# Second image's router on VectorE and GpSimd: counting who is ahead, with exponentials made from tanh

## The edit

For the second image alone: Pool makes the residual sum `h2` and the doubled features `xd2`. ScalarE gives tanh(x/2), from which VectorE makes exp(x) = (1 + tanh)/(1 - tanh). The top 2 are found by counting: Pool subtracts every pair of an expert's logits (8 x 8 a token, `ahead`), VectorE compares and sums, and an expert with fewer than 2 ahead of it is kept (a constant settles ties). Pool adds across experts and makes the weights. The second image's `yield`s, which place the steps between the blocks, are set anew. The constants grow by 64 columns.

```diff
@@ -74,6 +74,7 @@
 MOST_ODDS = 1e30
 LR, WD, MAX_ALR, EPS_ADAM = 0.001, 0.01, 0.1, 1e-8
 EPS_LN, EPS_RMS, EPS_TOP = 1e-5, 1e-6, 1e-9
+TOP, LEAST_FLOAT = 2, 1.2e-38
 NEG, LOWEST = -1e30, -3e38
 Q_ROWS = 128
 
@@ -95,7 +96,8 @@
 C_LOW64 = C_DEN + 128
 C_MAXROW = C_LOW64 + 1
 C_RANK = C_MAXROW + NH
-C_ALL = C_RANK + NT * NE
+C_BEAT = C_RANK + NT * NE
+C_ALL = C_BEAT + NE * NE
 
 
 F_KV, F_W1, F_W1T, F_KT, F_COLS = 0, 2 * D, 3 * D, 4 * D, 6 * D
@@ -131,6 +133,7 @@
         c[64 + h, C_MAXROW + h] = -1
     c[:, C_RANK:C_RANK + NT * NE] = np.tile(np.arange(NE, 0, -1), NT)
     c[:, C_HALF:C_HALF + NT] = -0.5
+    c[:, C_BEAT:C_ALL] = (np.tril(np.zeros((NE, NE)), -1) + np.triu(np.full((NE, NE), LEAST_FLOAT), 1) + np.eye(NE)).reshape(-1)
     c[:64, C_MEAN:C_MEAN + 64] = 1 / D
     c[64:, C_MEAN + 64:C_MEAN + 128] = 1 / D
     for half in range(2):
@@ buffers @@
+        minus = sb("minus", [TP, NT])
+        ahead = sb("ahead", [TP, NT, NE, NE])
@@ -594,7 +602,7 @@
 
             setting = Steps(pool, S["pool_set"])
             first_settings = [(mean_w[:], 1.0 / D), (eps_ln[:], EPS_LN)]
-            settings = [(ln_bias[:, 0:1], EPS_RMS * EPS_LN), (ln_bias[:, 1:2], EPS_LN), (x_rows[:, :, D:D + 1], 1.0)]
+            settings = [(minus[:], -1.0), (ln_bias[:, 0:1], EPS_RMS * EPS_LN), (ln_bias[:, 1:2], EPS_LN), (x_rows[:, :, D:D + 1], 1.0)]
             for i in range(OWN):
                 settings += [(v1[i][:], 0.0), (mx[i][:], 0.0), (kx[i][64:, :, :].bitcast(F32), 1.0),
                              (v1[i][:, :, :, HD:HD + 1], 1.0)]
@@ -680,10 +688,45 @@
             def after(i):
 
                 yield
+                if i:
+                    pool.wait_ge(S["wo_used"], OWN)
+                    nc.gpsimd.tensor_tensor(h2[i][:], h2[i][:], x2[i][:], ALU.add).then_inc(S["rest_ready"], 1)
                 rstd(st2, S["var_post"], S["rstd_post"], i + 1)
                 yield
+                if i:
+                    nc.gpsimd.tensor_tensor(xd2[:], x2[i][:].unsqueeze(2).broadcast_to([TP, NT, 2, D]),
+                                            st2[:, 3, :].unsqueeze(2).unsqueeze(3).broadcast_to([TP, NT, 2, D]),
+                                            ALU.mult).then_inc(S["xd2_ready"], 1)
+                yield
 
             def route(i):
+
+                if not i:
+                    yield
+                    return
+                for _ in range(POOL_ROUTE):
+                    yield
+                link, G = setting.link, nc.gpsimd
+                rs = lambda k: rt[:, k, :, :]
+
+                def across(k, src):
+
+                    link(G.tensor_tensor(rt[:, 6, :, 0:4], src[:, :, 0:4], src[:, :, 4:8], ALU.add))
+                    link(G.tensor_tensor(rt[:, 6, :, 4:6], rt[:, 6, :, 0:2], rt[:, 6, :, 2:4], ALU.add))
+                    link(G.tensor_tensor(st2[:, k, :], rt[:, 6, :, 4], rt[:, 6, :, 5], ALU.add))
+
+                pool.wait_ge(S["logit_read"], OWN)
+                G.tensor_tensor(ahead[:], rs(0).unsqueeze(2).broadcast_to([TP, NT, NE, NE]),
+                                rs(0).unsqueeze(3).broadcast_to([TP, NT, NE, NE]), ALU.subtract).then_inc(S["ahead_ready"], 1)
+                pool.wait_ge(S["odds_r"], 1)
+                across(1, rs(1))
+                link(G.tensor_scalar(st2[:, 1, :], st2[:, 1, :], EPS_TOP, None, ALU.mult))
+                pool.wait_ge(S["chosen"], 1)
+                across(6, rs(5))
+                link(G.tensor_tensor(st2[:, 6, :], st2[:, 6, :], st2[:, 1, :], ALU.add))
+                link(G.tensor_tensor(st2[:, 6, :], st2[:, 6, :], minus[:], ALU.pow))
+                pool.wait_ge(S["wt_ps"], 2)
+                G.tensor_tensor(wt[:], rs(5), st2[:, 6, :].unsqueeze(2).broadcast_to([TP, NT, NE]), ALU.mult).then_inc(S["wt_ready"], 1)
                 yield
 
             def spread(i):
@@ -1539,11 +1582,12 @@
                 evacuate(xmh, 128, AFTER_BANK[i], "xd2_ps", "xmh_ready", i, 2, 1)
                 yield
 
-                for k in range(4 if i else 3):
+                for k in range(3):
                     yield
 
                 act.wait_ge(S["logit_read"], i + 1)
-                nc.scalar.activation(rt[:, 1, :, :], rt[:, 0, :, :], ACT.Exp).then_inc(S["exp_r"], 1)
+                nc.scalar.activation(rt[:, 1, :, :], rt[:, 0, :, :], ACT.Tanh if i else ACT.Exp,
+                                     scale=0.5 if i else 1.0).then_inc(S["exp_r"], 1)
                 yield
 
             def spread(i):
@@ -1901,11 +1945,13 @@
                 dve.wait_ge(S["wo_used"], i + 1)
                 yield
                 variance(x2[i][:], False, S["var_post"], link, st2, sq2[:])
-                V.tensor_tensor(h2[i][:], h2[i][:], x2[i][:], ALU.add).then_inc(S["rest_ready"], 1)
-                yield
-
-                dve.wait_ge(S["rstd_post"], i + 1)
-                twice(xd2, x2[i][:], st2, S["xd2_ready"])
+                if not i:
+                    V.tensor_tensor(h2[i][:], h2[i][:], x2[i][:], ALU.add).then_inc(S["rest_ready"], 1)
+                yield
+
+                if not i:
+                    dve.wait_ge(S["rstd_post"], i + 1)
+                    twice(xd2, x2[i][:], st2, S["xd2_ready"])
                 assert post.n == D_AFTER, post.n
                 yield
 
@@ -1926,18 +1972,28 @@
                 lg = P[0:TP, AFTER_BANK[i], 0:2 * NT * NE].rearrange("p (t k e) -> p t k e", k=2, e=NE)
                 link(V.tensor_copy(rs(2), lg[:, :, 0, :]))
                 link(V.tensor_tensor(rs(2), rs(2), lg[:, :, 1, :], ALU.add))
-                if i:
-                    yield
                 link(V.reduce_max(st2[:, 0, :], rs(2), axis=AX.X))
                 V.tensor_tensor(rs(0), rs(2), over_tiles(st2[:, 0, :], NE), ALU.subtract).then_inc(S["logit_read"], 1)
                 dve.wait_ge(S["logit_read"], i + 1)
                 yield
+                if i:
+                    dve.wait_ge(S["exp_r"], OWN)
+                    link(V.tensor_scalar(rs(7), rs(1), -1.0, 1.0, ALU.mult, ALU.add))
+                    link(V.reciprocal(rs(7), rs(7)))
+                    V.scalar_tensor_tensor(rs(1), rs(1), 1.0, rs(7), ALU.add, ALU.mult).then_inc(S["odds_r"], 1)
+                    yield
+                    dve.wait_ge(S["ahead_ready"], 1)
+                    link(V.tensor_tensor(ahead[:], ahead[:], con[0:TP, C_BEAT:C_BEAT + NE * NE].rearrange("p (e f) -> p e f", f=NE
+                                           ).unsqueeze(1).broadcast_to([TP, NT, NE, NE]), ALU.is_ge))
+                    yield
+                    link(V.reduce_sum(rs(4), ahead[:], axis=AX.X))
+                    V.scalar_tensor_tensor(rs(5), rs(4), TOP, rs(1), ALU.is_lt, ALU.mult).then_inc(S["chosen"], 1)
+                    yield
+                    return
 
                 link(V.scalar_tensor_tensor(rs(3), rs(0), 0.0, rank, ALU.is_equal, ALU.mult))
                 link(V.reduce_max(st2[:, 6, :], rs(3), axis=AX.X))
                 link(V.tensor_tensor(rs(4), rank, over_tiles(st2[:, 6, :], NE), ALU.is_equal))
-                if i:
-                    yield
                 link(V.scalar_tensor_tensor(rs(2), rs(4), NEG, rs(0), ALU.mult, ALU.add))
                 link(V.reduce_max(st2[:, 5, :], rs(2), axis=AX.X))
                 yield
@@ -1948,13 +2004,10 @@
                 yield
                 link(V.tensor_tensor(rs(5), rank, over_tiles(st2[:, 6, :], NE), ALU.is_equal))
                 link(V.tensor_tensor(rs(5), rs(5), rs(4), ALU.add))
-                if not i:
-                    yield
+                yield
 
                 dve.wait_ge(S["exp_r"], i + 1)
                 link(V.reduce_sum(st2[:, 1, :], rs(1), axis=AX.X))
-                if i:
-                    yield
                 link(V.tensor_tensor(rs(5), rs(1), rs(5), ALU.mult))
                 link(V.reduce_sum(st2[:, 6, :], rs(5), axis=AX.X))
                 link(V.scalar_tensor_tensor(st2[:, 6, :], st2[:, 1, :], EPS_TOP, st2[:, 6, :], ALU.mult, ALU.add))
@@ -2036,6 +2089,7 @@
 ATTENTION_TURN = ("omm" + "ppppqppq" + "xxxxq" * 4 + "xxd" + "x" * 8 + "u" + "x" * 15 +
                   "sysyu" + "syysysy" * 7 + "t" + "syysysy" + "sysysy" + "sysysys" + "zyzt" +
                   "zzzbc" + "zzzza" * 2 + "zza" + "zzzzr" * 2 + "g" + "zzr" * 5 + "hw")
+POOL_ROUTE = 4
 EXPERT_TURN = "eea" * 3 + "er" * 12 + "ev"
 EXPERT_TURN2 = "eeefef" + "e" * 15 + "g"
```

More of the change, by code:

```diff
@@ L446, in vit_block @@
             "rstd_post": "Pool: its 1 / root mean square",
-            "rest_ready": "DVE: all residual terms but the experts",
+            "rest_ready": "DVE for the first image, Pool for the second: all residual terms but the experts",
             "post_steps": "DVE: one step of the chain in after()",
             "route_steps": "DVE: one step of the chain in route()",
-            "xd2_ready": "DVE: the experts' input, each token twice",
+            "odds_r": "DVE: the second image's exponentials",
+            "ahead_ready": "Pool: the second image's logits, each less each other",
```

(6 more changed lines are left out.)

## The computation

```python
x = x + y @ wo.T
flat = _rmsnorm(x, ln2_w).reshape(-1, Cx)
probs = softmax(flat @ router_w.T)                  # 8 experts
tp, ti = top_k(probs, 2)
tp = tp / (sum(tp) + 1e-09)
weights = sum(tp[..., None] * one_hot(ti, NE), axis=1)
for e in range(NE):
    hh = silu(flat @ w1[e].T) * (flat @ w3[e].T)
    out = out + weights[:, e:e + 1] * (hh @ w2[e].T)
return x + out                                      # plus residual terms from the stages before
```

## The kernel as it stood

| what | us |
|---|---|
| median of 3 executions | 292.98 (292.79 to 293.38) |
| the profiled execution's own time | 294.53 |
| its span, the slowest core | 292.7 (the others 288.3 to 290.7) |
| first image's experts, slowest core | about 218 to 257 |
| TensorE busy in 219 to 230 | 9.12 of 11.00 |
| TensorE busy in 230 to 241 | 10.85 of 11.00 |
| TensorE busy in 241 to 248, granted clock | 3.80 of 7.00, 0.88 |
| VectorE busy in 241 to 248 | 6.66 of 7.00 |
| TensorE busy in 248 to 256, granted clock | 8.00 of 8.00, 0.89 |
| TensorE busy in 256 to 283 | 26.94 of 27.00 |

### Its profile

The page is one execution under the profiler, slowest core; times in us unless marked ns, Lnnn a source line. Parts: engine busy times, 40 slices in busy tenths (PEclk is TensorE's granted clock), DMA queues, the critical chain, the costliest instruction groups (busy, mean ns, idle before and its releaser), DMA issues.

```text
span 292.7 us, 8967 instructions; the slowest of 8 cores (288.3 to 292.7 us)
## 1 busy us (share of the span) xinstructions
PE 261.4 (89%) x3738; PEld 164.8 (56%) x3738; DVE 206.3 (70%) x478; ACT 179.9 (61%) x334; POOL 54.6 (19%) x75
## 2 busy tenths in 40 slices
PE   3899887999999999888997899998888995999996
PEld 1255434666756667536873555545446564676563
DVE  2277874999998995848999587645467779456652
ACT  1788984887898982586372446776764472434430
POOL 7004410322100000420200220325022013120311
PEclk9999995999999999798599799999999998999999
DMA  6751691000000000000000000000003300242000
GB/s 155 203 160 37 142 249 60 4 4 2 4 4 4 6 4 6 0 0 2 0 1 0 3 0 2 1 1 2 0 0 99 103 25 0 77 111 67 1 16 13
DMA packets 8088, 11.49 MB, mean 39 GB/s; under 512 B 3088, under 2 KB 5808, under 8 KB 8048
## 3 DMA queue, kind: packets, MB, share of 16 engines
q1 hardware_dynamic: 8048, 10.92, 14.2%
HBM read 10.47 MB, written 0.45 MB: 37 GB/s over the span
## 4 chain that ended last, share of the span: by engine, by line
PE 68%; DVE 13%; ACT 9%; issue 6%; POOL 1%; DMA 1%; SPq 0%; DVEq 0%; ACTq 0%
PE P L1210 10%; PE P L752 8%; PE P L793 8%; PE P L758 7%; PE P L1077 5%; PE P L809 4%; PE P L1130 3%; PE P L1223 3%; PE P L1117 3%; PE P L1235 2%; ACT logv L1289 2%; ACT pt L1510 2%; DVE sq L1859 2%; PE P L811 2%; PE P L961 1%
## 5 line engine op out<-in xcount | busy, mean ns | idle before, releaser
L1568 ACT ACTIVATE su<-P 128x448 f32<-128x448 f32 (+3 forms) x48 | 23.9, 499 | 38.2 <-PE P L1210 32.3
L1210 PE MATMUL P<-xm,wmh 128*128 128x448 f32 (+3 forms) x96 | 35.9, 376 | 4.6 <-DVE hh L2004 4.3
L1510 ACT ACTIVATE pt<-P 112x672 f32<-112x672 f32 (+3 forms) x44 | 27.2, 645 | 19.3 <-PE P L1117 18.7
L2004 DVE TENSOR_TENSOR hh<-su,P 128x448 f32<-128x448 f32 (+3 forms) x48 | 26.3, 560 | 9.5 <-ACT su L1568 8.4
L1210 PE MATMUL P<-xm,wml 128*128 128x448 f32 (+3 forms) x96 | 33.0, 346 | 0.0
L1077 PE MATMUL P<-kx,qx 128*112 128x336 f32 (+4 forms) x80 | 27.3, 387 | 3.0 <-DVE mx L1859 1.9
L1210 PEld LDWEIGHTS P<-xm,wmh 128*128 128x128 f32 (+1 forms) x96 | 17.9, 187 | 13.7 <-DVE hh L2004 7.2
L617 POOL TENSOR_TENSOR x_rows<-x_rows,alr_rows 128x512 f32<-128x512 f32 (+1 forms) x13 | 15.7, 1224 | 52.8 <-DVE error L1729 31.6
L1117 PE MATMUL P<-qx,kx 128*112 128x336 f32 (+2 forms) x88 | 21.8, 342 | 3.7 <-ACT pt L1510 1.9
L1278 ACT ACTIVATE dz_rows<-P 128x512 f32<-128x512 f32 (+1 forms) x26 | 15.0, 577 | 15.6 <-PE P L793 15.6
L809 PEld LDWEIGHTS P<-dz_rows,x_rows 64*64 64x64 f32 x392 | 19.4, 134 | 8.7 <-issue 8.6
(11 more groups left out here) (219 smaller groups left out, 627.8 us busy)
## 6 DMA issues: line engine op xcount, KB each, us to landing
x1f<-in_patches SPq DMA_DIRECT2D x4, 512.0 KB, 4.8
pt<-wts_rows SPq DMA_DIRECT2D x16, 112.0 KB, 3.2
mraw<-in_w SPq DMA_DIRECT2D x8, 181.0 KB, 4.2
pt<-wts_rows SPq DMA_DIRECT2D x16, 84.0 KB, 2.7
x1f<-in_patches SPq DMA_DIRECT2D x3, 256.0 KB, 4.9
rope<-in_rope SPq DMA_DIRECT2D x2, 294.0 KB, 6.0
con<-in_con SPq DMA_DIRECT2D x1, 416.0 KB, 6.9
w<-in_w SPq DMA_DIRECT2D x1, 384.0 KB, 7.7
```

What stands on the lines that cost most here:

```text
L1210: last = mm(P[0:m, b + n % 2, 0:width(c)], w[:, o:o + m], xm[j][:, tok_cols(c)], start=(w is wmh), stop=(w is wml))
L1510: nc.scalar.activation(pt[0:TP, (11 * i + n) % 2, 2 * hp:2 * hp + 2, q0:q1], P[0:TP, b:b + 2, unread:unread + q1 - q0], ACT.Exp, scale=flo ...
L1568: nc.scalar.activation(su[0:r, n % 2, 0:w], P[0:r, 2 + n % 2, 0:w], ACT.Silu).then_inc(S["silu_done"], 1)
L2004: V.tensor_tensor(hh[0:r, (8 * j + g) % 4, m % 3, 0:w], su[0:r, m % 2, 0:w], P[0:r, 4 + m % 2, 0:w], ALU.mult).then_inc(S["hh_ready"], 1)
```

## On the chip

The edit saved 1.3% of the run time.

| | before | after |
|---|---|---|
| median, us | 293.09 (292.79 to 293.38) | 289.08 (287.89 to 290.5) |
| ratio after / before | | 0.9865, 95% interval 0.9819 to 0.9911 |
| the profiled execution's own time, us | 294.53 | 287.89 |
| its span, slowest core, us | 292.7 | 286.0 |

Forecast were 290.7 us and a range of 289.3 to 292.3. The median of the kernel before has one more execution here than in the table ahead of the prediction (292.98 us). Some executions of any kernel here are slower, with one die at a lower clock, and every ratio in this text leaves them out.

A forecast was written before the change was run, and what follows sets the result against it. TensorE was taken to bound the first image's experts, except where it waits for VectorE's `hh`. Terms -4.2 - 0.5 + 1.2 + 0.6 = -2.9 us, with 0.6 held back, gave 290.7 us, 289.3 to 292.3 in 8 cases of 10.

The forecast's parts named there:

- TensorE's two waits for `hh`: Second image's router: TensorE's waits of 1.42 and 1.78 us, with the slow matmuls, vanish nearly whole, minus 4.2 us together.
- 0.6 us of new waiting: Pool's all-pairs difference, about 1.2 us, stalls VectorE's neighbouring steps and VectorE waits for it; 0.6 us reaches TensorE.
- Slow matmuls behind the waits: After the two router waits matmuls run slower, 0.61 us against 0.42 us, put at 1.0 us in all.
- The debt began with ScalarE's two table loads around the exponential: VectorE's router delay began with ScalarE's table loads, 1.28 us each way; the change removes both.
- Router operations stretched beside Pool: Ahead of `hh`, a small VectorE sum of SBUF operands took 1.20 us while Pool ran its 1.14 us sum.
- Doubled features 1.2 us later from Pool: Features on the chain: Pool estimated at 2.3 us for 896 elements, 1.2 us later than VectorE; TensorE waits.
- the wait before it: With the residual sum off VectorE, the `hh` behind that sum comes 0.5 us earlier.
- 0.6 us held back for another limit: Of the -2.9 us sum, 0.6 us held back for what another limit shows, giving 290.7 us.

## Afterwards

### Why the prediction was wrong: the direction and the waits were right, the clock was sized at half

The main cause of the 4.0 us is this. In the kernel before, VectorE reached the third pair's product with routing weights with half of its router (11 of 20 operations) still to do. That product and the next each let a Pool sum of 1.14 us start, and a VectorE operation with both inputs in SBUF took 1.20 us beside it in place of 0.22 us. `hh` stood behind, TensorE waited 1.42 and 1.78 us, and then its clock fell. Counting who is ahead takes ten operations in place of twenty (the prediction counted eighteen) and, in the earlier steps, lets VectorE finish before that product. Holding only those two Pool sums back in the kernel before, with all router operations and both table loads kept, cut the stage from the second image's output projection to its first expert product from 37.92 to 35.53 us (means of 8 cores) and the time to 0.9876 of before (0.9805 to 0.9948). The whole change brought the stage to 33.78 us and the time to 0.9865 (0.9819 to 0.9911). The times alone do not separate these two kernels; the stage does.

- **TensorE's two waits for `hh` would vanish nearly whole, with 0.6 us of new waiting: near.** 3.20 us went and 0.91 us came, a net gain of 2.29 us for 2.6 forecast. The new wait stands where three small operations that turn tanh into the exponential hold up an `hh`.
- **Slow matmuls behind the waits, put at 1.0 us in all: wrong, the failed step.** With the low clock, the products behind the second wait, the turned weights and the last products up to the next w2 product (246.35 to 250.34) took 3.99 us on the slowest core; the same work took 2.41 us after (241.07 to 243.48). That first stretch on that core alone is 1.58 us. Averaged over 8 cores, the part up to the turned weights lost 0.83 us (1.84 against 1.01) and the part behind 1.29 us (9.65 against 8.36), 2.1 us together. The prediction went by one pair of matmuls of one core (0.61 against 0.42 us) and did not add up the stretch. With 2.1 us in the place of its 1.0, and all else as it stood, its forecast would have been 289.6 us, inside its range. In the kernel with the Pool sums held back, two cores kept the clock and six did not, at the same waits, and that alone was worth 1.57 us. By the Trainium skill, "TensorE: Matmul & The Clock Gate", section "What's actually happening", the clock has just two levels, 1.2 and 2.4 GHz. The trace agrees: after the change the granted clock was 1.00 throughout this stage, and the 0.88 on average in 241 to 248 before covers matmuls of one shape (128 x 336) at two speeds, 0.32 us up to 244.26 and 0.48 us from 246.76.
- **The debt began with ScalarE's two table loads around the exponential: oversized.** With the exponential made from tanh in the kernel before, by three more operations of VectorE, and nothing else changed, both loads were gone and the first wait shrank by only 0.29 us (1.42 to 1.13 us). The second grew from 1.78 to 2.79 us, as much as the three added operations held VectorE (1.02 us), and the stage grew by 0.90 us. With the exponential and its loads (1.28 us each) put back into the changed kernel, and the three operations out again, the stage grew by just 0.34 us.
- **Router operations stretched beside Pool: right in the reading, too small in weight.** The rows of 1.20 and 1.14 us were read as one of several causes and got no term of their own. With Pool's sums held back they were worth 2.4 us of stage, 1.7 us of it in the waits and the rest in the clock. The Trainium skill, "SBUF — State Buffer", section "Who interferes with whom", says that a VectorE instruction with two SBUF inputs contends with a GpSimd instruction that reads SBUF, through a shared read interface, and that one with at most one SBUF input outside the two-port modes does not. By that rule all that meets Pool's sum in SBUF pairs waits for it and `hh`, which reads PSUM too, does not; the traces agree (1.20 us against 0.22 us; an `hh` that started at 223.75 after the change, beside Pool's 1.68 us for the features, kept its 0.62 us).
- **Doubled features 1.2 us later from Pool: right in kind, oversized.** Pool took 1.68 us for the 896 elements, not 2.3, and its power 1.49 us, not 1.79. The wait for the features grew by 0.86 us, and the wait before it shrank by 0.52 us as forecast. With the residual sum and the features put back on VectorE in the changed kernel, the stage took 0.34 us less.
- **0.6 us held back for another limit: not needed.** No other limit showed: TensorE is busy 9.94 of 10.00 us in 241 to 251 after the change. This took the forecast further from the measured time than any term but the clock's.

By terms: -3.20 + 0.91 (waits) - 2.12 (clock) - 0.52 + 0.86 (sum and features) = -4.07 us, for 4.14 us measured in the stage. The prediction's terms gave -2.9, and -2.3 after the 0.6 held back. Two of its smaller misses nearly cancel by luck: 0.31 us too little new waiting, 0.34 us too much for the features.

The kernel with the Pool sums held back stands 1.75 us of stage behind the changed one. On the two cores whose clock held it is 0.58 us, so the other 1.17 us is clock. The changed kernel also carries the 0.34 us that the sum and the features cost on Pool, so its router is 0.92 us ahead (34.36 against 33.44 us). What stays open is how these 0.92 us divide between fewer operations, their place and the table loads. And no run shows why Pool's power was 0.3 us shorter.

### What to carry to other kernels

Look, before counting an engine's operations, for the ones that are longer than their like, and at what Pool runs at that moment: one wait that moved two Pool operations was worth 2.4 us of stage here, where the whole rewriting gave 4.1 us. Two table loads of 1.28 us each cost TensorE a few tenths of a microsecond here, so ask of such a load whether the wait would be there without it. Where a wait is followed by a low clock, add up the whole stretch on every core, since the fall can cost as much as the wait: 1.57 us beside 1.52 us of waits, where Pool's two sums were held back.

### What the runs showed of the hardware

- Pool took 1.14 us for a sum of two tensors of 448 elements a partition, 1.68 us for 896 outputs from repeated inputs, and 0.93 us for 448 outputs from 56 repeated inputs. A term scaled by outputs alone was too high.
- Pool's second power of -0.5 on 7 elements took 1.78 us where the residual sum was VectorE's (five kernels), and 1.49 or 1.50 us where Pool had made that sum ahead of it (three kernels). The first image's took 1.78 to 1.80 us at 0.70 us behind another kind of Pool operation, so idle time does not settle it. Timeline of Pool in the changed kernel with sum and features back on VectorE (core 1), then in the kernel before with both on Pool (core 2):

```profile
220.77 1.78 POOL L632 TENSOR_TENSOR st<-st,con 112x7 f32<-112x7 f32 x1 [9.39 <-DVE st L1629]
```

```profile
221.81 1.50 POOL L624 TENSOR_TENSOR st<-st,con 112x7 f32<-112x7 f32 x1 [1.43 <-DVE st L1600]
```

- The contention goes both ways. In the changed kernel a Pool sum of 7 elements, which takes 0.21 us by itself, took 0.46 us when it started at 235.52 beside VectorE's comparison of two SBUF tensors (235.28 to 235.92). A VectorE operation with a constant, so with one SBUF input, took 0.39 us beside Pool's differences and 0.19 us where Pool was idle: two SBUF inputs are not needed for a collision.
